# Gated cross-attention block with an int8/ternary feed-forward: the last row tile in halves, shared roots, the first x tile loaded alone

### What is the reference?

```python
def xattn(x, weight):                      # per batch; blocks of 128
    xq = quant_dequant_act_1x128(x)        # fp8 e4m3, scale 448 / max(amax, 1e-4)
    wq = quant_dequant_weight_128x128(weight)
    return einsum('emk,enk->emn', xq, wq)

def bit_linear(x, w):                      # x: int8 by row maximum; w: ternary by mean of |w|
    return einsum('bsh,oh->bso', activation_quant(x), weight_quant(w))

def ffn(x, w_gate, w_up, w_down, ln_weight):
    h = silu(bit_linear(x, w_gate)) * bit_linear(x, w_up)
    h = rms_norm(h, ln_weight)             # ln_weight * h * rsqrt(mean(h*h) + 1e-6)
    return bit_linear(h, w_down)

x = x + tanh(g_xattn) * xattn(layernorm(x), ctx)
x = x + tanh(g_ffn) * ffn(layernorm(x), w_gate, w_up, w_down, ln_weight)
```

### Which lines change?

Tile 7 goes through `silu`, `h`, weighting, maximum, quantisation, turn, move and down product in two halves of 512 columns. Its second half is quantised by POOL, its first by DVE, and ACT moves both. For batch entries 0 and 1 (tiles 0 to 3) the root and the inverse are made for two tiles at once. The first x tile is a load of its own from the sync engine, the second a load from ACT's queue. Several steps go to other engines, and the lists are put in another order.

| step | before | after |
|---|---|---|
| rounding of the down weights | POOL | ACT |
| quantisation of h, tiles 0 and 1 | ACT | POOL |
| quantisation of h, tile 2 | POOL | ACT |
| quantisation of h, tile 3 | DVE | POOL |
| quantisation of h, tile 6 | ACT | DVE |
| weighting of h, tile 5 | POOL | DVE |
| move of q3T, tiles 3 and 7 | DVE | ACT |
| move of q2T, batch entries 2, 3 | DVE, ACT | ACT, DVE |
| quantisation of x1, entries 0, 3 | ACT, POOL | POOL, ACT |
| halves of x, first four tiles | ACT | DVE |
| centring of x, tiles 2, 3 | ACT, DVE | POOL, ACT |
| centring of x1, tiles 1, 3, 4 | POOL, DVE, ACT | ACT, ACT, POOL |
| move of the turned weights 0, 3 | DVE, ACT | ACT, DVE |

```diff
-        SPLIT = ()
+        SPLIT = (7,)
+        PAIRED = (0, 1)
+        def tiles3(t):
+            return slice(t - t % J, t - t % J + J) if t // J in PAIRED else slice(t, t + 1)
...
-            load_x(0)
+            load_x_tile(0)
...
             def root_3(t):
-                pool.wait_ge(s_sumsq, t + 1)
-                pool.tensor_tensor(m3[:, t, 1:2], sumsq[:, t:t + 1], half[:, t:t + 1], ALU.pow).then_inc(s_rms, 1)
+                ts = tiles3(t)
+                pool.wait_ge(s_sumsq, ts.stop)
+                pool.tensor_tensor(m3[:, ts, 1], sumsq[:, ts], half[:, ts], ALU.pow).then_inc(s_rms, 1)
...
+            def weigh_half(t, c):                       # POOL
+                pool.wait_ge(s_h, t + 1 + c)
+                pool.tensor_tensor(hw[:, t % HW_BUFS, cols_of(c)], h[:, t % 3, cols_of(c)], lnw[:, cols_of(c)],
+                                  ALU.mult).then_inc(s_hwh[c], 1)
+            def quant_half(t, c):                       # POOL for c = 1, DVE for c = 0
+                pool.wait_ge(s_scale3, scaled3(t))
+                pool.tensor_scalar(q3[:, t % 2, cols_of(c)], hw[:, t % HW_BUFS, cols_of(c)], inv3[:, t, 0:1], MAGIC,
+                                   ALU.mult, ALU.add).then_inc(s_q3h[c], 1)
...
             # the end of POOL's list
-            weigh_h(7)
+            weigh_half(7, 0)
+            down_gains(4)
+            weigh_half(7, 1)
             root_3(7)
-            down_gains(4)
             down_gains(5)
             down_gains(6)
-            add_x1(1)
+            quant_half(7, 1)
+            add_x1(2)
             down_gains(7)
-            add_x1(2)
...
         def _(act):
+            act.dma_start(x_sb[:, 1, :], x_v[:, 0, 1]).then_inc(d_x_second, 16)
...
             # the end of ACT's list
             gate(6)
-            move_q3(1)
             square_sum(5)
-            gate(7)
-            scale_down(1)
-            square_sum(6)
+            quant_3(2)
+            gate_half(7, 0)
+            gate_half(7, 1)
             move_q3(2)
+            square_sum(6)
+            scale_down(1)
             quant_3(4)
+            move_q3(3)
             scale_down(2)
             quant_3(5)
             move_q3(4)
+            move_q3(5)
             square_sum(7)
-            move_q3(5)
-            quant_3(6)
             move_q3(6)
+            move_half(7, 0)
+            move_half(7, 1)
...
             # the end of DVE's list
-            gated(7)
-            move_q3(3)
+            gated_half(7, 0)
+            row_invert3(5)
             h_amax(6)
+            gated_half(7, 1)
+            row_max3(6)
             residual(3)
-            row_max3(6)
             row_invert3(6)
-            h_amax(7)
+            quant_3(6)
+            amax_half(7, 0)
+            residual(4)
+            amax_half(7, 1)
             row_max3(7)
+            row_max3_more(7)
             row_invert3(7)
-            quant_3(7)
-            residual(4)
+            quant_half(7, 0)
             residual(5)
-            move_q3(7)
             residual(6)
             residual(7)
...
             # the end of PE's list
+            turn_q3(6)
             down(5)
-            turn_q3(6)
-            turn_q3(7)
             down(6)
+            turn_half(7, 0)
+            turn_half(7, 1)
+            down_half(7)
             down(7)
```

More of the change, by code:

```diff
@@ L256, in flamingo_gated_block @@
         s_q3 = [sem(f"h_quantised{t}") for t in range(T)]
+        s_hwh = [sem(f"h_weighted_half{c}") for c in range(2)]
+        s_q3h = [sem(f"h_quantised_half{c}") for c in range(2)]
         s_q3Th = [sem(f"h_transposed_half_on_chip{c}") for c in range(2)]
@@ L272, in flamingo_gated_block, with rooted @@
         Y_SHARED = (1, 2)
-        SPLIT = ()
+        SPLIT = (7,)
         def cols_of(c):
             return slice(c * F // 2, (c + 1) * F // 2)
+        PAIRED = (0, 1)
+        def tiles3(t):
+            return slice(t - t % J, t - t % J + J) if t // J in PAIRED else slice(t, t + 1)
+        def rooted(t):
+            return t + 1 - sum(b in PAIRED for b in range(t // J + 1)) + (t // J in PAIRED and t % J == 0)
         def scaled3(t):
-            return S3 * (t + 1) + (t in SPLIT)
+            paired = sum(b in PAIRED for b in range(t // J))
+            return S3 * tiles3(t).stop - paired - (t // J in PAIRED) + (t in SPLIT)
         def fb(buf, r, k):
@@ L499, in _ @@
             x_gains(0)
+            scale_ctx(0)
             centre_x(4)
-            scale_ctx(0)
             ctx_gain(0)
+            centre_x(6)
+            root_1(1)
+            centre_x(7)
+            scale_ctx(1)
             attn_gain(0)
+            ctx_gain(1)
+            weight_unit(GATE)
+            x_gains(1)
+            scale_x(1)
             attn_gain(1)
[L505 to L509, removed]
@@ L510, in _ @@
[L510 removed]
             centre_x1(0)
[L512 removed]
             weight_unit(UP)
[L514 removed]
             root_2(0)
+            attn_gain(2)
             weight_unit(DOWN)
[L517 to L519 removed]
+            attn_gain(3)
+            quant_2(0)
             row_scales(0)
+            ternary(DOWN)
             root_2(1)
[L522 to L523 removed]
+            add_x(6)
+            centre_x1(4)
@@ L524, in _ @@
+            root_2(2)
             row_scales(1)
-            add_x(6)
-            root_2(2)
             add_x(7)
             weigh_h(0)
-            root_3(0)
             row_scales(2)
+            weigh_h(1)
+            root_3(1)
             centre_x1(6)
-            weigh_h(1)
             root_2(3)
-            root_3(1)
             weigh_h(2)
-            root_3(2)
+            quant_3(0)
+            quant_3(1)
+            row_scales(3)
             down_gains(0)
-            quant_2(3)
@@ L684, in scale_down, with gate_half, move_half @@
                 act.activation(y[:, t, :], ps_down[t], ACT.Copy, scale=down_gain[:, t:t + 1]).then_inc(s_ya, 1)
+            def gate_half(t, c):
+                act.wait_ge(s_gmm, t + 1)
+                act.wait_ge(s_rows, t // J + 1)
+                act.wait_ge(s_h, t - 1)
+                act.activation(silu[:, t % 2, cols_of(c)], ps_g[:, cols_of(c)], ACT.Silu,
+                               scale=row_scale[:, t, GATE:GATE + 1]).then_inc(s_silu, 1)
+            def move_half(t, c):
+                act.wait_ge(s_q3p, t + 1 + c)
+                act.wait_ge(s_dmm, t - 1)
+                act.activation(q3T[:, t % 2, c * FC // 2:(c + 1) * FC // 2].rearrange("p c m -> p (c m)").bitcast(F32),
+                               spare[(t + c) % 2][:, 0:BANK // 2], ACT.Copy).then_inc(s_q3Th[c], 1)
@@ L700, in _ @@
             move_weights(1)
+            halve_x(1)
             move_weights(2)
-            halve_x(1)
-            move_weights(3)
             move_ctx(1)
-            centre_x1(2)
-            quant_2(0)
+            centre_x1(1)
+            round_weights(DOWN)
             move_x(1)
             move_q2(0)
-            quant_2(1)
+            centre_x1(2)
+            centre_x1(3)
+            part_attn(6)
             gate(0)
-            part_attn(6)
-            centre_x1(4)
             part_attn(7)
@@ L714, in _ @@
             centre_x1(5)
+            quant_2(1)
+            gate(1)
             move_q2(1)
             square_sum(0)
-            gate(1)
             quant_2(2)
-            move_weights(4)
[L720 to L726, removed]
+            gate(2)
+            square_sum(1)
+            move_q2(2)
+            gate(3)
+            centre_x1(7)
+            square_sum(2)
@@ L727, in _ @@
+            gate(4)
+            move_weights(4)
+            quant_2(3)
+            gate(5)
             square_sum(3)
+            move_q3(0)
+            square_sum(4)
+            move_q3(1)
             move_down_sums()
[L729 to L733, removed]
             gate(6)
-            move_q3(1)
             square_sum(5)
-            gate(7)
+            quant_3(2)
+            gate_half(7, 0)
+            gate_half(7, 1)
@@ L783, in x_invert, with halve_x @@
                 dve.reciprocal(x_inv[:, ts, :], x_m[:, ts, :]).then_inc(s_xscale, 1)
+            def halve_x(i):
+                ts = slice(i * HT, (i + 1) * HT)
+                dve.wait_ge(s_xv[i], 1)
+                dve.tensor_scalar(x_parts[:, i, 0], x_v8[:, ts, :], 0.5, None, ALU.mult,
+                                  saturate=False).then_inc(s_xhalf[i], 1)
             def halve_ctx(i):
@@ L973, in residual, with gated_half, amax_half, row_max3_more @@
                                          ALU.add).then_inc(s_y, 1)
+            def gated_half(t, c):
+                dve.wait_ge(s_silu, t + 1 + c)
+                dve.wait_ge(s_umm, t + 1)
+                dve.wait_ge(s_rows, t // J + 1)
+                dve.wait_ge(s_sumsq, t - 2)
+                dve.wait_ge(s_hw[t - 3], 1)
+                dve.scalar_tensor_tensor(h[:, t % 3, cols_of(c)], ps_u[:, cols_of(c)], row_scale[:, t, UP:UP + 1],
```

(133 more changed lines are left out.)

106 lines of the change are left out of this document (44 added, 62 removed).

### What did one profiled run look like?

One profiled execution on the slowest core, in us unless ns is written; L12 is line 12 of the kernel. 1 busy time (PEld: TensorE's weight loads), 2 busy tenths in 40 slices (PEclk: granted clock), 3 DMA queues, 4 the chain that ended last, 5 costly groups with the idle time before them and its releaser, 6 DMA issues.

```text
span 73.2 us, 1385 instructions
## 1 busy us (share of the span) xinstructions
PE 49.6 (68%) x400; PEld 33.6 (46%) x400; DVE 63.5 (87%) x156; ACT 54.6 (75%) x80; POOL 61.4 (84%) x92
## 2 busy tenths in 40 slices
PE   0000147996853799956873996997979789886850
PEld 0000027975740688922421742562735346774730
DVE  0198999989999999969999999999999998969850
ACT  6040063899999895987999999999999968995000
POOL 6836749999799989989699999999999999999500
PEclk9999999999999555699999999999999999999999
DMA  0888999999200000000000000000000000000392
GB/s 11 287 239 311 327 344 365 349 401 405 112 0 4 0 9 4 0 0 0 0 0 0 4 0 9 0 0 0 0 0 0 0 0 4 9 0 0 143 347 83
DMA packets 4859, 6.90 MB, mean 94 GB/s; under 512 B 244, under 2 KB 3572, under 8 KB 4852
## 3 DMA queue, kind: packets, MB, share of 16 engines
q1 hardware_dynamic: 4852, 6.82, 27.2%
HBM read 5.77 MB, written 1.05 MB: 93 GB/s over the span
## 4 chain that ended last, share of the span: by engine, by line
POOL 35%; DVE 30%; issue 19%; PE 5%; DMA 4%; ACT 3%; DVEq 1%; POOLq 1%
POOL hw L465 10%; DVE h L929 4%; DMA x_sb<-in_x_dram 4%; POOL m L434 3%; DVE x_amax L769 3%; DVE amax L941 3%; DVE x L881 3%; POOL c_gain L393 3%; POOL m L469 3%; DVE q L959 2%; POOL x1c L438 2%; POOL x_v L375 2%; DVE bn L755 2%; POOL x_unit L454 2%; POOL gain L406 2%
## 5 line engine op out<-in xcount | busy, mean ns | idle before, releaser
L465 POOL TENSOR_TENSOR hw<-h,lnw 128x1024 f32<-128x1024 f32 x7 | 15.8, 2260 | 0.0
L929 DVE SCALAR_TENSOR_TENSOR h<-ps_u,row_scale,silu 128x1024 f32<-128x1024 f32 x8 | 10.2, 1279 | 0.2 <-issue 0.2
L941 DVE TENSOR_REDUCE amax<-hw 128x1 f32<-128x1024 f32 x8 | 9.7, 1207 | 0.6 <-POOL hw L465 0.6
L1215 PE MATMUL ps_u<-wuT,q2T 128*128 128x512 f16 x32 | 8.2, 377 | 2.5 <-DVE h L929 2.5
L654 ACT ACTIVATE silu<-ps_g,row_scale 128x1024 f32<-128x1024 f32 x8 | 8.9, 1109 | 0.1
L662 ACT ACTIVATE h_sq<-h 128x1025 f16<-128x1025 f32 x8 | 8.5, 1058 | 0.0
L1215 PE MATMUL ps_g<-wgT,q2T 128*128 128x512 f16 x32 | 8.2, 379 | 0.2
L1122 PE MATMUL ps_x<-ident_f,c_pmax 128*32 128x128 f32 x4 | 1.2, 414 | 8.8 <-DVE c_pmax L817 8.8
L1266 PE MATMUL ps_d<-wdT,q3T 128*128 128x256 f16 x48 | 6.2, 273 | 0.7 <-DVE q3T L966 0.3
L755 DVE BATCH_NORM_STATS2 bn<-x_sb 128x6 f32<-128x256 f32 x8 | 3.1, 409 | 3.4 <-DMA x_sb<-in_x_dram 3.4
L1215 PEld LDWEIGHTS ps_u<-wuT,q2T 128*128 128x128 f16 x32 | 2.6, 96 | 7.0 <-issue 5.0
(11 more groups left out here) (130 smaller groups left out, 159.3 us busy)
## 6 DMA issues: line engine op xcount, KB each, us to landing
x_sb<-in_x_dram SPq DMA_DIRECT2D x4, 256.0 KB, 3.9
ctx_sb<-in_ctx_dram SPq DMA_DIRECT2D x2, 512.0 KB, 5.6
wg_sb<-in_L_ffn_w_gate_dram SPq DMA_DIRECT2D x1, 1024.0 KB, 8.9
wu_sb<-in_L_ffn_w_up_dram SPq DMA_DIRECT2D x1, 1024.0 KB, 11.3
wd_sb<-in_L_ffn_w_down_dram SPq DMA_DIRECT2D x1, 1024.0 KB, 12.4
out_dram<-y SPq DMA_DIRECT2D x3, 256.0 KB, 2.1
lnw<-in_L_ffn_ln_weight_dram SPq DMA_DIRECT2D x1, 512.0 KB, 9.8
out_dram<-y SPq DMA_DIRECT2D x2, 128.0 KB, 1.8
```

What stands on the lines that cost most here:

```text
L465: pool.tensor_tensor(hw[:, t % HW_BUFS, :], h[:, t % 3, 0:F], lnw[:, :], ALU.mult).then_inc(s_hw[t], 1)
L929: dve.scalar_tensor_tensor(h[:, t % 3, 0:F], ps_u[:, :], row_scale[:, t, UP:UP + 1], silu[:, t % 2, :], ALU.mult, ALU.mult).then_inc(s_h, 1)
L941: dve.tensor_reduce(amax3[:, t:t + 1], hw[:, t % HW_BUFS, :], AX.X, ALU.max, apply_absolute_value=True).then_inc(s_amax3, 1)
L1215: last = pe.matmul(ps[:, c * BANK:(c + 1) * BANK], q2T[:, (t // J) % 2, t % J, k, :], wT[:, k, c * BANK:(c + 1) * BANK], start=(k == 0), s ...
```

### What were the times without the change?

| | |
|---|---|
| time, median of 3 | 75.1 us |
| profiled execution | 74.97 us, span 73.2 us, mean granted TensorE clock 0.953 |
| PE busy | 49.6 us (68%) |
| DVE busy | 63.5 us (87%) |
| ACT busy | 54.6 us (75%) |
| POOL busy | 61.4 us (84%) |

### What did the forecast say?

DVE, ACT and POOL were taken as all nearly full from about 16 to 65 us, then tile 7 passes through them in a row. Terms -1.6 + 1.0 - 0.2 = -0.8 us gave 74.3 us, range 72.9 to 75.8 us.

### Did it help?

Run time went up by 1.2%.

| | before | after |
|---|---|---|
| time, median | 74.94 us (6 runs, 74.80 to 75.11) | 75.73 us (6 runs, 75.40 to 76.26) |
| ratio after to before | | 1.0115, 95% interval 1.009 to 1.0139 |
| profiled execution | 74.97 us, span 73.2 us | 75.64 us, span 73.8 us |

What follows compares the result with a forecast made beforehand.

Steps and rivals of the forecast that it cites:

- tile 7 in halves: Inverse of tile 7 to last residual: 2.1 us instead of 3.7 us, 1.6 us less.
- a later scale of tile 7: Ahead of tile 7's inverse: about 1.9 us more ACT work delays the square sum, so the inverse comes 1.0 us later.
- the start: First x tile loaded alone lets DVE start before 3.42 us, where it waited for a load; 0.2 us less.
- on two engines and overlapped: Tile 7's quantisation, turn, move and down product, in halves on two engines at once, take 2.1 us.
- ACT's square sum of tile 7: Late in ACT's list: ends near 66.7 us instead of 64.72 us; root, two maxima and inverse follow near 67.9 us.
- The rival mechanisms: From the experiments: POOL's order, with time DVE's weighting takes from it, sets tile 7's scale; or DVE's late h does.
- The way to lose that the prediction named: ACT's middle: down-weight rounding delays it by its full 2.0 us, plus later square sum; about 76.3 us; chance of slower 0.24.

Runs made afterwards that it cites:

- POOL's order: Changed kernel with POOL's addition for output tile 1 and down gain of tile 4 put behind tile 7's two weightings and root; 77.34 us, ratio 1.0344.
- DVE's order: Changed kernel with DVE's maximum of tile 6 put behind the second half of h of tile 7; 76.49 us, ratio 1.0218.

### Why the prediction missed

The forecast was 74.3 us, 0.8 us less than the 75.1 us known for the kernel before; measured were 75.73 us, 0.8 us more than the 74.94 us of its six runs. That lies just inside the stated range, up to 75.8 us, but on the other side of the kernel before. The sum was -1.6 us for tile 7 in halves, +1.0 us for a later scale of tile 7, -0.2 us for the start. In the profiles the halves gave -0.9 us, and the inverse that ends the scale came 1.26 us later, the start included, where +0.8 us were expected. Another 0.24 us lie behind the last residual, where the forecast had nothing: the last two stores took 2.1 us to land in the median instead of 1.8 us. That makes the 0.6 us by which the spans differ.

**The halves: right in sign, 0.9 us instead of 1.6 us.** Quantisation, turn, move and down product between the end of tile 7's inverse and the start of the last residual were to take 2.1 us instead of 3.7 us. They took 2.77 us in the changed kernel. This is the term with the largest error, 0.7 us, and the step that failed in it is "on two engines and overlapped": the two quantisations did not overlap. DVE's half ran from 68.19 us for 0.48 us. POOL's was recorded from 68.26 us and took 0.98 us. 1,024 columns take POOL 1.12 us when it is alone, so 512 would take about 0.56 us, an estimate from that row, and some 0.4 us of the 0.98 us are a wait for DVE. TensorE then waited for POOL's half:

```profile
69.30 0.40 PE L1313 MATMUL ps_spare<-ident,q 128*128 128x128 f16 x4 [0.16 <-POOL q L516]
```

The other 0.3 us were not separated. With tile 7 whole in the changed kernel the time was 76.61 us, so the halves are worth 0.9 us there, about 0.6 us of it behind the inverse. Put alone into the kernel before, with the turn of tile 7 behind the down product of tile 6, they made it slower, 75.31 us against 74.87 us: the first half was ready at 67.68 us and was turned only at 69.28 us. Whether they pay by themselves with the turn ahead of that product was not run.

**The later scale: near the size forecast, for another reason.** The prediction had ACT's square sum of tile 7 end at 66.7 us and hold the scale, for a scale 1.0 us later. The square sum with its readout ended at 65.86 us, and POOL took the root only at 66.75 us, behind its own weighting; ACT was not what it waited for. The inverse was 1.26 us later all the same, although `h` of tile 6 began 0.73 us earlier, so 2.0 us were lost between the two. That the size came near is luck. This step of the prediction failed: it summed ACT's list and never DVE's and POOL's. Between the end of `h` of tile 6 and the scale of tile 7 DVE worked 7.98 us before and 10.50 us after, and was idle 0.7 us of 11.16 us; POOL worked 9.17 us before and 10.96 us after, and was idle 0.2 us. The weighting of tile 5 (1.2 us) and the quantisation of tile 6 (0.8 us) had been given to DVE, a residual and a maximum had moved behind that `h`, and another residual ahead of the scale; a quantisation and a move (1.5 us together) had left.

**What the prediction did not have at all: the two engines shut each other out.** DVE's weighting, with both operands in SBUF, stretched POOL's weighting of tile 6 from 2.36 to 3.34 us; with one operand read from PSUM POOL's step took 2.37 us. DVE's quantisation of tile 6 took 0.79 us in the changed kernel, where it came just ahead of POOL's weighting, and 1.33 to 1.89 us in every variant in which all its columns met POOL's weighting of tile 7. The Trainium skill says this in "SBUF — State Buffer", section "Who interferes with whom": a DVE instruction with two inputs in SBUF, or one in a mode that uses both ports, and a GpSimd instruction that reads SBUF hold the shared pair one at a time, for the whole instruction. The trace agrees that one of the two waits, with the numbers above. The kernel before had it too: this down gain of one column took 0.78 us while DVE quantised tile 3 until 59.76 us.

```profile
59.17 0.78 POOL L474 TENSOR_SCALAR down_gain<-m,inv,w_unit 128x1 f32<-128x1 f32 x1
```

**The main cause**, then, is that the change put two more such steps on DVE into the stretch ahead of tile 7's scale, where neither DVE nor POOL has slack. In the changed kernel the path runs through POOL: its weighting of tile 6 was 1.0 us longer and its down gain 0.5 us longer beside these two steps, and DVE's last maximum waited for POOL's second half weighting. Cutting DVE's weighting of tile 5 to an eighth gave nothing (75.76 us), since DVE then reached the quantisation just as POOL began to weight, and that took 1.89 us. With the quantisation cut to an eighth the kernel took 75.52 us, with both cut 75.31 us; the spread of the runs does not tell these two apart. With both cut 128 columns still took 1.38 us beside POOL. Letting that short step read PSUM instead, with the same amount of work, made it 0.35 us and the kernel 74.72 us, level with the one before (ratio 0.9979, interval 0.9947 to 1.0011). So 1.0 us, a little more than the loss, hangs on these two steps; 0.6 us of it was shown to be mutual exclusion and not work. How the other 0.4 us divides between DVE's work and POOL's stretched weighting was not separated. The cuts take about 1.4 us of work off DVE and leave a wrong result, so they show what the two steps cost, not a version that could be used.

**The rival mechanisms.** POOL's order of work does not hold the scale by itself: with POOL's second weighting 1.1 us earlier the inverse of tile 7 came 0.5 us later after `h` of tile 6, and the kernel took 77.34 us, in part because two additions put last held the stores. DVE's late second half of `h` does not hold it by itself either: with it 1.2 us earlier the kernel took 76.49 us. The changed lists are balanced on a point where DVE's quantisation just slips in ahead of POOL's weighting. Four edits lost it: POOL's order, DVE's order, the weighting with one operand in PSUM, and the weighting cut short.

**The start.** DVE began its statistics at 3.20 us instead of 3.42 us, as forecast, but the first maximum of x began at 5.76 us against 5.80 us: it waited for the centring on ACT. The 0.2 us did not arrive.

**The way to lose that the prediction named**, the rounding of the down weights delaying ACT's middle, did not occur in the profiled execution: `h` of tile 6 was early, not late. What part the runs' spread has in the rest is open: the changed kernel's six times lie 0.86 us apart, those of before 0.31 us, and the two spans of the profiles differ by 0.6 us where the medians differ by 0.8 us.

### What carries over to other kernels?

When work moves between engines, sum the list of every engine between two fixed points, not only of the one that seems full; here DVE got 2.5 us more in such a stretch and POOL 1.8 us, and the prediction looked at ACT. Look for pairs of DVE and POOL steps that will run side by side: a step whose duration is longer than its like elsewhere, with no idle time ahead of it, may be waiting inside, and freeing either engine may only move the meeting. Splitting a step between DVE and POOL did not halve it here: of 0.48 us and about 0.56 us of quantisation, 1.05 us were spent. Before the last tile is split, look at what stands ahead of its halves on the next engine; here a down product there held the first half back by 1.6 us.

### What did the runs show of the hardware that was not expected?

A short DVE step does not escape such a meeting: 128 columns took 1.38 us instead of 0.33 us beside POOL's instruction of 1.27 us. What counts is when POOL ends: in five profiles DVE's quantisation of 1,024 columns ended 0.54 to 0.56 us after POOL's weighting had ended, whenever it had begun, and the one of 128 columns 0.08 us after. Nor does the recorded start tell who goes first: DVE's quantisation was recorded at 64.81, 65.12 and 65.22 us, 0.03 to 0.08 us ahead of POOL's weighting each time, and it was the one that waited, while POOL's instruction took its usual 1.26 or 1.27 us. A POOL instruction of one column was stretched from 0.34 to 0.87 us by a DVE step of 0.79 us.

The clock granted to TensorE fell to about half (1.2 of 2.4 GHz) for two to five of the 40 slices in most profiles, at different times. In the changed kernel and its variants, which are alike up to `h` of tile 6, that `h` began at 55.68 to 55.99 us where the clock was full up to there (once) or fell only between 22 and 30 us (three times), and at 56.34 to 56.90 us in the five profiles where it fell, or fell again, between 33 and 39 us. The first four executions lay within 0.13 us of the median time of their kernel, the other five 0.4 to 1.0 us above it. So some of the spread of these kernels arises ahead of that `h`; whether the fall of the clock is its cause was not tested.
